# Attention with exponentials of 1024 columns, four score and two look-ahead banks, and values of two key tiles together in the last item

## What was changed

Items one to three use four score banks, and one exponential reads two of them (1024 columns); the last item keeps three banks and exponentials of 512 columns. The look-ahead has two banks instead of three, in the projection as well. The order of scores and looks on TensorE is different, and values of two key tiles are done together in the last item too. The banks of the output and of the sums move by one.

```diff
--- before.py
+++ after.py
@@ -1355,7 +1355,7 @@
 
 
 
-    BANKS = 3
+    BANKS = 2
     HEAD = 3
 
     def __init__(self, nc, mem, early, small, common, KB):
@@ -1803,7 +1803,8 @@
     U = KT * HG
 
     RING = 4
-    BANKS = 3
+    PBANKS = 3
+    BANKS, LAST_BANKS = 4, 3
 
 
     PER_TILE = ([3, 3, 3, 4] * 4 + [3, 3, 1, 1, 1] + [3] * 11 + [3, 3, 1, 1, 1] + [3, 4, 3, 4, 4, 4, 3, 3, 1])
@@ -1833,18 +1834,23 @@
     def count(item, per_item, done):
         return per_item * item + done
 
+    def bank_of(n):
+
+        return n % (BANKS if n < U * END else LAST_BANKS)
+
     with ExitStack() as stack:
         m = Memory(nc, stack, "att", whole)
         kst, qst, v = early.kst, early.qst, early.v
         weights = Weights(m, "w", [(by_rows(dram["wp_t"]), wp)])
         psum = common.psum
-        ps_st, ps_o, ps_sum = psum[:, 0:BANKS, :], psum[:, 3, :], psum[:, 4, :]
+        ps_st, ps_o, ps_sum = psum[:, 0:BANKS, :], psum[:, 4, :], psum[:, 5, :]
         s = m.sem
         dve_done, o_scaled, oh_done = s("dve_done"), s("o_scaled"), s("oh_done")
         score_mm, exp_done, pv_mm, pool_done, sum_mm, rec_done, o_copied, on_done = (s(n) for n in (
             "score_mm", "exp_done", "pv_mm", "pool_done", "sum_mm", "rec_done", "o_copied", "on_done"))
         tiles = [(item, kt) for item in range(ITEMS) for kt in range(KT)]
-        PAIR_AT = range(2, KT * END + 1, 2)
+        LAST_TILE = KT * ITEMS - 1
+        PAIR_AT = range(2, KT * ITEMS - 1, 2)
 
         def sync(sp, beside):
             sp.wait_ge(*before.more["cleared"])
@@ -1883,8 +1889,9 @@
 
             act.wait_ge(*before.more["cleared"])
             for item, kt in tiles:
-                for h in range(HG):
-                    wait(act, score_mm, count(item, U, HG * kt + h + 1))
+                together = 2 if item < END else 1
+                for h in range(0, HG, together):
+                    wait(act, score_mm, count(item, U, HG * kt + h + together))
                     if h == 0:
                         wait(act, pv_mm, count(item, KT, kt - RING + 1))
                         old = (kt - RING) % KT
@@ -1893,8 +1900,9 @@
                             wait(act, pool_done, pool_after(of, old))
                         if of == END and old in DVE_SUMS[END]:
                             wait(act, dve_done, dve_after(old))
-                    act.activation(prob[:, kt % RING, h], ps_st[:, count(item, U, HG * kt + h) % BANKS, :], ACT.Exp).then_inc(exp_done, 1)
-                    if kt == 0 and h == 1 and item > 0:
+                    at = bank_of(count(item, U, HG * kt + h))
+                    act.activation(prob[:, kt % RING, h:h + together], ps_st[:, at:at + together, :], ACT.Exp).then_inc(exp_done, together)
+                    if kt == 0 and h == 2 - together and item > 0:
                         copy_out(item - 1)
 
         def vector(dve):
@@ -1955,11 +1963,11 @@
                     if item in (0, 2):
                         pe.wait_ge(early.ones_back[item // 2], 32 if item == 0 else 16)
                     pe.wait_ge(looks.negmax_loaded[item % 2], 32 * (item // 2 + 1))
-                if n < BANKS:
-
-                    pe.wait_ge(before.more["v"], KT - BANKS + n + 1)
-                wait(pe, exp_done, n - BANKS + 1)
-                pe.matmul(ps_st[:, n % BANKS, :], kst[item % 3][:, h, kt * P:(kt + 1) * P], qst[item % 3][:, h, :],
+                if n < PBANKS:
+
+                    pe.wait_ge(before.more["v"], KT - PBANKS + n + 1)
+                wait(pe, exp_done, n - (BANKS if n < U * END else LAST_BANKS) + 1)
+                pe.matmul(ps_st[:, bank_of(n), :], kst[item % 3][:, h, kt * P:(kt + 1) * P], qst[item % 3][:, h, :],
                           start=True, stop=True).then_inc(score_mm, 1)
 
             def add_sums(rhs, start, stop):
@@ -1998,21 +2006,23 @@
                 if item == END:
 
                     beside(pe, kt)
-                looks.tensor(pe, cut[0], cut[1])
+                    looks.tensor(pe, cut[0], cut[1])
                 score(item, kt, 1)
-                for m_ in (n - 2, n - 1) if n in PAIR_AT else (n - 1,) if item == END and kt > 0 else ():
+                if item < END:
+                    looks.tensor(pe, cut[0], cut[1])
+                for m_ in (n - 2, n - 1) if n in PAIR_AT else (n - 1,) if n == LAST_TILE else ():
                     if tiles[m_][1] in PE_SUMS[tiles[m_][0]]:
                         sums(*tiles[m_])
                 if kt == 2 and item > 0:
                     finish(item - 1)
-                for m_ in (n - 2, n - 1) if n in PAIR_AT else (n - 1,) if item == END and kt > 0 else ():
+                for m_ in (n - 2, n - 1) if n in PAIR_AT else (n - 1,) if n == LAST_TILE else ():
                     values(*tiles[m_])
                 if n not in PAIR_AT:
                     looks.tensor(pe, cut[1], cut[2])
                 score(item, kt, 2)
+                score(item, kt, 3)
                 if n in PAIR_AT:
                     looks.tensor(pe, cut[1], cut[2])
-                score(item, kt, 3)
                 looks.tensor(pe, cut[2], cut[3])
             wait(pe, dve_done, DVE_OPS)
             add_sums(acc[:, END % 2], False, False)
@@ -2052,8 +2062,8 @@
         st = m.at("st", [P, len(BY_DVE), 6], F32, early.gap_at + 256 + D * 4 + 160)
         mv = m.at("mv", [P, len(BY_DVE), 2], F32, early.gap_at + 256 + D * 4 + 224)
 
-        ps_o, ps_sum = common.psum[:, 3, :], common.psum[:, 4, :]
-        ps = [common.psum[:, bank, :] for bank in (5, 6, 7, 0)]
+        ps_o, ps_sum = common.psum[:, 4, :], common.psum[:, 5, :]
+        ps = [common.psum[:, bank, :] for bank in (6, 7, 3, 0)]
         s = m.sem
         const_loaded = s("const_loaded")
         xres_loaded = [s(f"xres_loaded{n}") for n in range(N)]
```

## The computation

```python
h = _sln(hidden, w, ln_g, ln_b, Wg, bg, Wb, bb)
qkv = (h @ Wqkv.T + bqkv).reshape(B, N, num_heads, hd, 3)
q = jnp.moveaxis(qkv[..., 0], 2, 1)
k = jnp.moveaxis(qkv[..., 1], 2, 1)
v = jnp.moveaxis(qkv[..., 2], 2, 1)
energy = jnp.einsum('bhqd,bhkd->bhqk', q, k)
att = jax.nn.softmax(energy, axis=-1) / D ** 0.5
out = jnp.einsum('bhqk,bhkd->bhqd', att, v)
out = jnp.moveaxis(out, 1, 2).reshape(B, N, D)
out = out @ Wp.T + bp
```

## The kernel as it stood

| what | value |
|---|---|
| time, median of 3 runs | 981.38 us (980.85 to 982.72) |
| profiled execution, its own time | 981.49 us |
| its span, slowest core | 979.7 us |
| TensorE matmul (PE) busy | 953.7 us (97%) |
| VectorE (DVE) busy | 618.8 us (63%) |
| ScalarE (ACT) busy | 431.9 us (44%) |
| 256 look-ahead reductions (L1422) | 160.7 us, 682 ns each |
| 256 exponentials (L1896) | 131.6 us, 614 ns each |
| DVE busy in 670 to 700, 700 to 730, 730 to 745, 745 to 765 us (projection) | 27.51, 25.19, 14.52, 18.24 us |
| PE busy in 765 to 812, 812 to 860, 860 to 912, 912 to 965 us (attention) | 46.88, 48.00, 50.76, 51.94 us |

### Its profile

How to read it: one execution, slowest core, us unless ns; L and a number is a source line. 1 busy time by engine, 2 the same in 40 slices (tenths; PEclk the granted TensorE clock), 3 DMA queues, 4 the chain that set the end, 5 groups by cost and what they waited for, 6 DMA issues and landing times. The chain is left out here.

```text
span 979.7 us, 13251 instructions; the slowest of 8 cores (976.4 to 979.7 us)
## 1 busy us (share of the span) xinstructions
PE 953.7 (97%) x4894; PEld 701.9 (72%) x4894; DVE 618.8 (63%) x929; ACT 431.9 (44%) x1006; POOL 300.9 (31%) x225
## 2 busy tenths in 40 slices
PE   5999999999999999999999999999999999999997
PEld 3777888887778888888888888878788544444343
DVE  4889988877854533234242444349899767666795
ACT  3864545445744312221221123154522566666675
POOL 1212232122101222022011201322420599999402
PEclk9999999999999999999999999999999999999999
DMA  8573342224253301111010132497597207010201
GB/s 272 159 196 132 123 150 77 81 71 143 92 156 115 111 26 51 33 43 44 22 43 22 61 91 64 129 138 189 125 193 166 62 1 162 2 43 1 55 1 43
DMA packets 49038, 90.31 MB, mean 92 GB/s; under 512 B 5403, under 2 KB 6151, under 8 KB 48776
## 3 DMA queue, kind: packets, MB, share of 16 engines
q1 hardware_dynamic: 46858, 85.36, 32.5%
q10 hardware_dynamic: 2116, 4.11, 2.1%
HBM read 58.38 MB, written 15.80 MB: 76 GB/s over the span
## 5 line engine op out<-in xcount | busy, mean ns | idle before, releaser
L1422 DVE TENSOR_REDUCE all_mx<-psum 128x1 f32<-128x512 f32 x256 | 160.7, 682 | 50.3 <-PE psum L1403 50.0
L1896 ACT ACTIVATE l_prob<-psum 128x512 f32<-128x512 f32 x256 | 131.6, 614 | 58.6 <-PE psum L1962 58.2
L1229 DVE CAST ff_gh<-ff_g 128x512 fp32r<-128x512 f32 x64 | 30.4, 476 | 187.8 <-ACT ff_g L1193 185.2
L1193 ACT ACTIVATE ff_g<-psum,l_cols 128x512 f32<-128x512 f32 x64 | 44.2, 690 | 235.1 <-PE psum L74 235.0
L1875 POOL TENSOR_TENSOR l_acc<-l_acc,l_prob 128x2048 f32<-128x2048 f32 x27 | 124.6, 4617 | 8.7 <-ACT l_prob L1896 5.6
L72 PE MATMUL psum<-l_rows_hi,l_w_lo 128*128 128x512 f32 x208 | 82.5, 397 | 1.1 <-DVE l_rows_lo L584 1.1
L74 PE MATMUL psum<-l_rows_hi,l_w_hi 128*128 128x512 f32 x208 | 81.3, 391 | 0.0
L73 PE MATMUL psum<-l_rows_lo,l_w_hi 128*128 128x512 f32 x208 | 81.3, 391 | 0.0
L72 PE MATMUL psum<-ff_w_hi,ff_gl 128*128 128x512 f32 x192 | 75.7, 394 | 0.3 <-DVE ff_w_lo L150 0.3
L1962 PE MATMUL psum<-all_qst,all_kst 98*128 98x512 f32 x192 | 74.8, 432 | 0.8 <-ACT l_prob L1896 0.8
L1403 PE MATMUL psum<-all_kst,all_qst 96*128 96x512 f32 x192 | 73.8, 403 | 1.5 <-DVE all_mx L1422 1.3
(11 more groups left out here) (281 smaller groups left out, 2148.3 us busy)
## 6 DMA issues: line engine op xcount, KB each, us to landing
win_sw<-win_ev SPq DMA_DIRECT2D x50, 128.0 KB, 2.1
ff_w_raw<-in_w_ff SPq DMA_DIRECT2D x20, 256.0 KB, 3.0
win_late<-in_x SPq DMA_DIRECT2D x16, 256.0 KB, 2.9
x<-win_late SPq DMA_DIRECT2D x16, 256.0 KB, 2.1
ff_xw<-x SPq DMA_DIRECT2D x16, 256.0 KB, 3.0
ff_xres<-x SPq DMA_DIRECT2D x16, 256.0 KB, 2.6
x<-ff_xo SPq DMA_DIRECT2D x16, 256.0 KB, 2.0
qkv_xw<-x SPq DMA_DIRECT2D x16, 256.0 KB, 6.1
```

Source lines behind the costliest of these rows:

```text
L1193: act.activation(g[:, c_ % 2], ps_f[c_ % 2], ACT.Gelu_apprx_tanh, bias=cols[:, COL["b_ff1"] + c_:COL["b_ff1"] + c_ + 1]).then_inc(gelu_don ...
L1422: dve.tensor_reduce(self.mx[:, p, col:col + 1], self.bank(at), AX.X, ALU.max).then_inc(self.done, 1)
L1896: act.activation(prob[:, kt % RING, h], ps_st[:, count(item, U, HG * kt + h) % BANKS, :], ACT.Exp).then_inc(exp_done, 1)
```

## A guess before measuring

TensorE was taken as nearly packed in items one to three, with looks delayed by the lost bank: 981.4 + 13 (rounds) - 2 (rounds with few looks) + 0 (last item) + 4 (projection) = 996 us, range 985 to 1006.

## Measured

New time over old: 1.0271, so slower.

The changed kernel takes 1008.6 us against 981.4 us, a ratio of 1.0271 (95% interval 1.0257 to 1.0286): 27 us slower. Some executions of the kernels compared here ran up to 13% longer, with the cores of a die at a lower granted clock; ratios and comparisons leave them out, and the three that remain of the changed kernel took 1007.8 to 1008.6 us.

What follows compares the result with a forecast made beforehand.

Steps and rivals of the forecast that it cites:

- The projection, forecast +4 us: Projection before items one to three: VectorE busy 18.24 of 20.00 us, so with less depth extra VectorE work stalls TensorE, +4 us.
- Items one to three, forecast +11 us in sum: Items one to three: looks waiting for reductions add 0.6 to 0.7 us a round, +13 us; rounds with few looks return 2.
- The long exponentials: Items one to three: longer exponentials and a fourth score bank can return only the some 0.25 us a round of waiting.
- The last item, forecast 0: Last item: pairing saves about 0.2 us per pair of tiles, scores waiting for exponentials cancel it, about nothing in sum.
- The strongest way to the other side: Whole kernel: VectorE catches up during values, paired looks hide behind scores, 7 us come back, 974 us; chance of faster 0.07.

## Looking back

### Why the prediction was right or wrong

The prediction was that the change loses its third look-ahead bank and gets little for it: 996 us, between 985 and 1006. The kernel took 1008.6 us. The direction and the main cause were right; the cost of the lost bank in the projection was put far too low, and the last item and the clock, which also lost time, were put at nothing.

- **Main cause.** The kernel before with its look-ahead banks cut from three to two, and nothing else, took 1.0233 times as long, about 1004.3 us against 981.5: 23 of the 27 us. With two banks a look can't leave until the reduction two looks back is done. In the projection the idle time of TensorE's weight loads before looks, 2.7 us on one core of the kernel before, was 20.3 us on one core of this run.
- **The projection, forecast +4 us: this term was mis-sized.** It lost 10.6 us on cores at full clock, and 12.0 on a core whose clock dropped there. With the third bank put back in the projection alone, that stretch went back from 121 to 110.0 us and the kernel to about 998 us. The profile before had the fact (VectorE busy for 18.24 of 20.00 us) and I gave it a guess. What it hides is that VectorE's other work comes in lumps, such as 1.5 us of statistics and a rest between two reductions. Three banks bridge that, two don't: three tiles with this layer-norm work grew from 4.09 to 5.43 us each, which makes 4.0 of the 10.6 us. The last ten tiles, nearly all with six looks, where VectorE is close to full, grew from about 4.17 to 4.76 (three of them) and 4.45 us (seven), 3.7 us together. The rest lies in tiles between and before.
- **Items one to three, forecast +11 us in sum: +12.4, nearly right, for a reason that was partly wrong.** The forecast was that in each round of two key tiles the third and fourth look wait for the reduction two looks back, leave at 1.7 and 2.3 us of the round and make it 0.6 to 0.7 us longer. In the round of six looks that was traced their weight loads start at 1.75 and 2.35 us, and the round grew by 0.61 us, from 6.28 to 6.89. But I put the cost down to looks placed back to back. With only the look-ahead banks cut to two, and a score between most looks, the same stretch still lost 11.1 us. The cost is the loop of a bank: 0.1 us from the release to the weight load, 0.1 to the matmul, 0.4 of matmul, 0.69 of reduction, 1.3 us for two looks, so that looks can leave one in 0.65 us, where TensorE places them 0.47 us apart while banks are free. In a round of seven looks the last two waited with three banks, 0.25 and 0.30 us, and the last five with two, 0.16 to 0.51 us. The 1.3 us beyond the 11.1 are a sum of small terms: with two look-ahead banks the fourth score bank gave back 1.9 us, the new order with short exponentials cost 1.4 and the long exponentials in the new order 1.8.
- **The long exponentials: forecast that they and the fourth score bank bring at most the 0.25 us a round which is lost to waiting.** The long ones brought less than nothing: with exponentials of 512 columns items one to three of the changed kernel took 157.7 us and not 159.5. In a busy stretch the merger saves ScalarE 4%, and ScalarE was idle some 2.5 us a round before the change, while a bank pair that is released in one piece makes scores wait. The fourth score bank by itself was worth 1.9 us.
- **The last item, forecast 0: it lost 2.2 us at full clock.** Pairing alone, put into the kernel before, cost 1.7 us. I had set a saving of 0.2 us a pair against waits of the same size. The saving was 0.14 us (1.86 us for a double values block against 2 x 1.00), the waits cost 0.38: scores behind a values block twice as long find ScalarE empty, three of them wait for its exponentials, one in 0.5 us, and two tiles took 5.88 us and not 5.64: 0.24 us a pair, 1.7 over seven pairs. The other 0.5 us is gone when the items before use exponentials of 512 columns (the last item then takes 52.3 us and not 52.8); why is not shown.
- **Not in the sum at all: the clock.** 10.6, 12.4 and 2.2 us make 25.2 of 27.2. The rest agrees with stretches of 3.4 us at half clock, which cost some 1.7 us each (a last item with one took 54.5 us and without it 52.8): in the profiled execution of the kernel before four of the eight cores had one such stretch, after the change every core had at least one and six of them more half-clock time than that. This is a reading of the traces, not an experiment.
- The strongest way to the other side, that VectorE catches up during the values, does happen: it is idle 2.9 us before each round. But a reduction done early helps only if the look has a bank to go into, and two looks are all that two banks hold.

The program divides eight banks, 4 + 1 + 1 + 2 after the change, so the fourth for scores had to come from somewhere. The Trainium skill, "PSUM — Partial Sum Buffer", section "The four PSUM rules", says that a matmul's output fits in at most one bank. The Trainium skill, "PSUM — Partial Sum Buffer", section "Specifications (TRN2)", gives eight banks a partition. The layout of this program agrees; no run here tried more.

### What to carry to other kernels

Before a buffer is taken from a ring, add up the loop of that ring: release, refill, use, divided by the number of buffers, and beside it the longest lump of other work that its consumer does between two items; both could be read from the timeline before the change and would have given 0.65 us a look and 1.5 us a lump. Look for all phases that share the ring: some two fifths of this loss (10.6 of 27 us) were in a phase that the change did not mean to touch. And merging two instructions on an engine that has idle time bought nothing here, while it made the scores wait in larger pieces: it cost 1.8 to 5.9 us.

### What the runs showed of the hardware

- Two exponentials of 1024 columns in a row take 1.94 us, eight of 512 columns 4.03. Per column this is 0.95 ns (1.94 over 2048) against 0.98 (4.03 over 4096), so 4% was all that the merger saved ScalarE in a busy stretch.
- TensorE's granted clock fell to half for 3.4 us behind a stretch in which TensorE had waited. In the kernel after, core 0:

```profile
707.00:710.50 3.50, 1.76 (x8) 1.09 (x8) 2.26 (x4) 1.51 (x4) 2.87 (x6) 1.00 0.19 63
710.50:714.00 3.50, 3.50 (x12) 2.81 (x11) 2.00 (x4) 1.07 (x3) 0.19 (x1) 0.51 0.04 15
```

TensorE was busy for 1.76 of 3.50 us, and the 3.5 us that follow ran at 0.51 of the clock, 1.2 GHz instead of 2.4. The same core has another such stretch, at 0.50, from 939.3 to 942.7 us, and its last item takes 54.5 us. Core 2 runs the same instructions there with similar waits, keeps the full clock and takes 52.8. So the time lost to a wait may be followed by a further 1.7 us, and which cores lose it differs within one execution; that the waits bring the clock down is read from the order in time, and what decides it on a core is not shown. The Trainium skill, "TensorE: Matmul & The Clock Gate", section "What's actually happening", says that a gate passes only part of the clock's pulses when TensorE has been less busy, half of them in the throttled state; the two levels in this trace agree, 0.50 and 1.00.
